# Propagation in seven chunks of 448 columns, with three quads of transposes in the next step's first row block

**Trace summary.** The page is one execution under the profiler, slowest core; times in us unless marked ns, Lnnn a source line. Parts: engine busy times, 40 slices in busy tenths (PEclk is TensorE's granted clock), DMA queues, the critical chain, the costliest instruction groups (busy, mean ns, idle before and its releaser), DMA issues. The chain is left out here.

```text
span 4180.2 us, 64992 instructions
## 1 busy us (share of the span) xinstructions
PE 3228.3 (77%) x17443; PEld 2200.8 (53%) x17443; DVE 2063.0 (49%) x6394; ACT 1049.9 (25%) x3183; POOL 1699.8 (41%) x1686
## 2 busy tenths in 40 slices
PE   3166666666667999999999999946877884788897
PEld 1155555555555444444444444424555664688886
DVE  3288777778883000000000000036888885677776
ACT  1133333333321000000000000025555552333332
POOL 1277777777771000000000000025666661577774
PEclk9566665665568999999999999976666556899999
DMA  8833333333324745674566456613222220545543
GB/s 320 274 106 101 101 101 101 101 101 101 101 81 164 285 179 187 220 254 181 188 224 251 177 188 231 235 45 81 66 66 65 66 64 3 159 136 137 137 136 95
DMA packets 274927, 606.91 MB, mean 145 GB/s; under 512 B 111496, under 2 KB 192062, under 8 KB 247262
## 3 DMA queue, kind: packets, MB, share of 16 engines
q1 hardware_dynamic: 193838, 433.09, 30.5%
q0 software_dynamic: 80448, 166.56, 15.0%
q10 hardware_dynamic: 576, 6.55, 0.4%
HBM read 546.93 MB, written 59.06 MB: 145 GB/s over the span
## 5 line engine op out<-in xcount | busy, mean ns | idle before, releaser
L1268 PE MATMUL prop_p_h<-prop_ring,all_acc 128*128 128x512 f32 (+1 forms) x2520 | 977.5, 547 | 0.0
L1268 PEld LDWEIGHTS prop_p_h<-prop_ring,all_acc 128*128 128x128 f32 x2520 | 449.1, 190 | 498.0 <-issue 497.4
L1295 DVE SCALAR_TENSOR_TENSOR all_acc<-prop_p_h,all_acc 128x512 f32<-128x512 f32 (+1 forms) x70 | 43.5, 622 | 1352.7 <-PE prop_p_h L1268 1352.7
L248 POOL MEMSET all_acc<- 128x13312 f32 (+1 forms) x3 | 28.0, 9342 | 1531.0 <-POOLq L65 1531.0
L1440 PE MATMUL tp_p_sum<-tp_pick,tp_msg 128*128 128x128 f32 x4160 | 491.0, 278 | 74.2 <-DVE tp_msg L1395 74.2
L1440 PEld LDWEIGHTS tp_p_sum<-tp_pick,tp_msg 128*128 128x128 f32 x4160 | 473.4, 192 | 92.2 <-issue 78.2
L624 POOL DMA_INDIRECT attn_gat<-scratch_kv_rows,all_index x416 | 420.3, 1010 | 230.1 <-issue 230.1
L624 POOL DMA_INDIRECT gat_gat<-scratch_xw_rows,all_index x416 | 399.1, 959 | 278.5 <-DVE gat_msg L806 131.4
L1344 POOL DMA_INDIRECT tp_gat<-scratch_tp_rows,all_index x416 | 423.1, 1017 | 166.0 <-issue 106.6
L614 POOL DMA_INDIRECT scratch_A<-attn_add,attn_to x416 | 409.4, 984 | 147.1 <-issue 147.1
L1306 ACT COPY all_acc<-prop_p_t 128x512 f32<-128x512 f32 (+1 forms) x70 | 37.8, 539 | 1365.9 <-PE prop_p_t L1233 1365.9
(11 more groups left out here) (245 smaller groups left out, 4979.8 us busy)
## 6 DMA issues: line engine op xcount, KB each, us to landing
prop_ring<-scratch_A SPq DMA_DIRECT2D x180, 1600.0 KB
scratch_A<-start_zeros SPq DMA_DIRECT2D x21, 1600.0 KB
attn_win<-scratch_q_rows SPq DMA_DIRECT2D x416, 64.0 KB
attn_key_row<-scratch_key SPq DMA_DIRECT2D x104, 256.0 KB
attn_gat<-scratch_kv_rows,all_index POOLq DMA_INDIRECT x416
scratch_A<-attn_add,attn_to POOLq DMA_INDIRECT x416
gat_gat<-scratch_xw_rows,all_index POOLq DMA_INDIRECT x416
gat_win<-scratch_dst_rows SPq DMA_DIRECT2D x416, 16.0 KB
```

What stands on the lines that cost most here:

```text
L248: nc.gpsimd.memset(area, 0.0).then_inc(cleaned, 1)
L1268: last = nc.tensor.matmul(p_h[:, a:z], h[:, k, :], rows[:, a:z], start=k == 0, stop=k == TAIL - 1)
L1295: nc.vector.scalar_tensor_tensor(ht[:, a:z], p_h[:, a:z], 1.0 - ALPHA, x01[:, a:z], ALU.mult, ALU.add).then_inc(evacuated, 1)
```

**Starting point.**

| what | value |
|---|---|
| median of three runs | 4177.86 us (4174.95 to 4179.28) |
| the profiled execution | 4181.94 us, span 4180.2 us |
| TensorE busy / its weight loads, whole span | 3228.3 us (77%) / 2200.8 us (53%) |
| DVE busy / ACT busy, whole span | 2063.0 us (49%) / 1049.9 us (25%) |
| mean granted TensorE clock, whole span | 0.806 |
| 1600 to 1742 us (inside the propagation): TensorE busy | 139.44 of 142.00 us, clock 0.99, DMA share 0.58 |
| matmuls of the propagation on the ring (L1268) | 2520, 977.5 us |
| matmuls of the propagation on kept blocks (L1268, first group) | 560, 232.9 us |

**Task.**

```python
def _spmm(edge_index, edge_vals, h, n_nodes):
    row, col = (edge_index[0], edge_index[1])
    msgs = edge_vals[:, None] * h[col]
    return jax.ops.segment_sum(msgs, row, num_segments=n_nodes)

def body(_, h):
    return (1.0 - ALPHA) * _spmm(edge_index, edge_vals, h, N_NODES) + ALPHA * x   # ALPHA = 0.1
return jax.lax.fori_loop(0, K_STEPS, body, x)                                     # K_STEPS = 10

x = _layernorm(x + _L1_gnn_ref(x, edge_index, edge_weight), axis=-1)
```

**Change tried.** The chunks become 448 columns wide (the seventh 437), each at the start of its own bank, while the first transposes of x still go by 512. The quads still span 512 columns, so a quad waits for the chunks that cover it. In the last row block quads 0 to 3 are transposed behind chunks 3 to 6; quads 4 to 6 go behind chunks 1, 3 and 5 of the first row block of the next step, and the step that follows the last has none. For the first step VectorE copies the last three quads of x to `ht` ahead of the loop, which takes the place of three ScalarE copies and of the transfer that doubled the tail's block.

```diff
-    CH = 512
+    BANK, CH = 512, 448
     chunks = [(k, min(k + CH, N)) for k in range(0, N, CH)]
+    wide = [(k, min(k + BANK, N)) for k in range(0, N, BANK)]
...
-        p_h = s.ps("p_h", [P, len(chunks) * CH])
+        p_h = s.ps("p_h", [P, len(chunks) * BANK])
+        p_chunk = [p_h[:, n * BANK:n * BANK + z - a] for n, (a, z) in enumerate(chunks)]
...
+        SOON = len(quads) - 3
+        back = list(range(SOON, len(quads))) + list(range(SOON))
...
             def flip_back(i, q):
                 a, z = quads[q]
-                pe.wait_ge(evacuated, (i + 1) * len(chunks) + (q + 1))
-                if q:
-                    pe.wait_ge(h_ready, (i + 1) * len(quads) + q)
+                needs = min(q + 2, len(chunks))
+                before = back.index(q)
+                if q >= SOON:
+                    pe.wait_ge(evacuated, i * len(chunks) + needs)
+                else:
+                    pe.wait_ge(evacuated, (i + 1) * len(chunks) + needs)
+                pe.wait_ge(h_ready, i * len(quads) + (SOON + before))
...
-                        last = nc.tensor.matmul(p_h[:, a:z], h[:, k, :], rows[:, a:z], start=k == 0,
+                        last = nc.tensor.matmul(p_chunk[n], h[:, k, :], rows[:, a:z], start=k == 0,
                                                 stop=k == TAIL - 1)
+                        if k == 0 and n in (1, 3, 5):
+                            flip_back(i, SOON + n // 2)
                         if k == TAIL - 1:
                             last.then_inc(block_done, 1)
-                            if n >= 2:
-                                flip_back(i, n - 2)
+                            if n >= 3:
+                                flip_back(i, n - 3)
...
-                for q in range(len(quads) - 2, len(quads)):
-                    flip_back(i, q)
...
                 dve.wait_ge(x_flipped, q + 1)
                 nc.vector.tensor_scalar(x01[:, a:z], p_h[:, a:z], ALPHA, None, ALU.mult).then_inc(x01_ready, 1)
+                if q >= SOON:
+                    nc.vector.tensor_copy(ht[:, a:z], p_h[:, a:z]).then_inc(x01_ready, 1)
+                if z == N:
+                    nc.vector.tensor_copy(ht[:, a + HALF:z + HALF], p_h[:, a:z]).then_inc(x01_ready, 1)
...
-                for q, (a, z) in enumerate(quads):
-                    act.wait_ge(flipped, i * len(quads) + (q + 1))
+                for n, q in enumerate(back):
+                    a, z = quads[q]
+                    act.wait_ge(flipped, i * len(quads) + (n + 1))
                     nc.scalar.copy(h[:, a:z, :], p_t[:, 0:z - a, :]).then_inc(h_ready, 1)
```

More of the change, by code:

```diff
@@ L1181, in propagate @@
     order = list(range(12)) + [TAIL] + list(range(12, TAIL))
-    CH = 512
+    BANK, CH = 512, 448
     chunks = [(k, min(k + CH, N)) for k in range(0, N, CH)]
-    assert (TAIL - KEEP) % SLOTS == 0 and N - TAIL * P <= HALF
-    pairs, spare = len(chunks) // 2, TAIL * P
+    wide = [(k, min(k + BANK, N)) for k in range(0, N, BANK)]
+    assert (TAIL - KEEP) % SLOTS == 0 and N - TAIL * P <= HALF and len(chunks) == len(wide)
+    pairs = len(chunks) // 2
+    spare = 2 * pairs * CH
     with Stage(nc, "prop") as s:
         kept = [s.sb(f"kept{k}", [P, NC])[:] for k in range(KEEP - 2)] + [c.acc[:, 3, 0:NC], c.den[:, 0:NC]]
-        tail = s.sb("tail", [P, pairs * CH + P])
+        tail = s.sb("tail", [P, (pairs + 1) * CH])
         ring = [s.sb(f"ring{k}", [P, NC]) for k in range(SLOTS)]
@@ L1192, in propagate @@
         ht, x01 = c.acc[:, 0, 0:NC], c.acc[:, 1, 0:NC]
-        p_h = s.ps("p_h", [P, len(chunks) * CH])
+        p_h = s.ps("p_h", [P, len(chunks) * BANK])
+        p_chunk = [p_h[:, n * BANK:n * BANK + z - a] for n, (a, z) in enumerate(chunks)]
         p_t = s.ps("p_t", [P, 4, P])
-        x_flipped, x01_ready, h_ready, evacuated, block_done, flipped, tail_in, doubled = (
-            s.sem(n) for n in ("x_flipped", "x01_ready", "h_ready", "evacuated", "block_done", "flipped", "tail_in",
-                               "doubled"))
+        x_flipped, x01_ready, h_ready, evacuated, block_done, flipped, tail_in = (
+            s.sem(n) for n in ("x_flipped", "x01_ready", "h_ready", "evacuated", "block_done", "flipped", "tail_in"))
         kept_in = [s.sem(f"kept_in{k}") for k in range(KEEP)]
@@ L1207, in _ @@
         def _(sp):
-            sp.dma_start(h[HALF:P, TAIL, :], c.x[0:HALF, TAIL, :]).then_inc(doubled, 16)
             for k in range(KEEP):
@@ L1214, in _ @@
                              by_pair[o]).then_inc(tail_in, 16)
-            sp.dma_start(tail[0:HALF, pairs * CH:], A[TAIL][0:HALF, spare:]).then_inc(tail_in, 16)
+            sp.dma_start(tail[0:HALF, pairs * CH:pairs * CH + N - spare], A[TAIL][0:HALF, spare:N]).then_inc(tail_in, 16)
             for k in range(SLOTS):
@@ L1240, in _ @@
                 last.then_inc(x_flipped, 1)
-            pe.wait_ge(h_ready, len(quads))
-            pe.wait_ge(x01_ready, len(quads))
+            pe.wait_ge(x01_ready, len(wide) + 4)
             with pe.Fori(0, STEPS) as i:
@@ L1246, in _ @@
                         pe.wait_ge(tail_in, 48)
-                        pe.wait_ge(doubled, 16)
                         pe.wait_ge(h_ready, i * len(quads) + len(quads))
@@ L1251, in _ @@
                             at = n // 2 * CH
-                            nc.tensor.matmul(p_h[:, a:z], h[own, TAIL, :], tail[own, at:at + z - a], start=False,
+                            nc.tensor.matmul(p_chunk[n], h[own, TAIL, :], tail[own, at:at + z - a], start=False,
                                              stop=False)
@@ L1278, in _ @@
                         pe.sem_inc(used[slot], 1)
-                for q in range(len(quads) - 2, len(quads)):
-                    flip_back(i, q)
         @block.vector
         def _(dve):
-            nc.vector.memset(ht[:, N:NC], 0.0)
-            for q, (a, z) in enumerate(chunks):
+            nc.vector.memset(ht[:, N:TAIL * P + HALF], 0.0)
+            nc.vector.memset(ht[:, N + HALF:NC], 0.0)
+            for q, (a, z) in enumerate(wide):
                 dve.wait_ge(x_flipped, q + 1)
                 nc.vector.tensor_scalar(x01[:, a:z], p_h[:, a:z], ALPHA, None, ALU.mult).then_inc(x01_ready, 1)
+                if q >= SOON:
+                    nc.vector.tensor_copy(ht[:, a:z], p_h[:, a:z]).then_inc(x01_ready, 1)
+                if z == N:
+                    nc.vector.tensor_copy(ht[:, a + HALF:z + HALF], p_h[:, a:z]).then_inc(x01_ready, 1)
             dve.sem_inc(evacuated, len(chunks))
@@ L1291, in _ @@
                     dve.wait_ge(block_done, i * len(chunks) + (n + 1))
[L1292 to L1295, removed]
+                    if z == N:
+                        own = slice(TAIL * P, N)
+                        nc.vector.scalar_tensor_tensor(ht[:, TAIL * P + HALF:N + HALF], p_chunk[n][:, TAIL * P - a:N - a],
+                                                       1.0 - ALPHA, x01[:, own], ALU.mult, ALU.add)
+                    nc.vector.scalar_tensor_tensor(ht[:, a:z], p_chunk[n], 1.0 - ALPHA, x01[:, a:z], ALU.mult,
                                                    ALU.add).then_inc(evacuated, 1)
@@ L1299, in _ @@
         def _(act):
-            for a, z in quads:
-                own = slice(0, HALF if a == TAIL else P)
-                nc.scalar.copy(h[own, a:z, :], c.x[own, a:z, :]).then_inc(h_ready, 1)
+            for a, z in quads[0:SOON]:
+                nc.scalar.copy(h[:, a:z, :], c.x[:, a:z, :]).then_inc(h_ready, 1)
             with act.Fori(0, STEPS) as i:
-                for q, (a, z) in enumerate(quads):
-                    act.wait_ge(flipped, i * len(quads) + (q + 1))
+                for n, q in enumerate(back):
+                    a, z = quads[q]
+                    act.wait_ge(flipped, i * len(quads) + (n + 1))
                     nc.scalar.copy(h[:, a:z, :], p_t[:, 0:z - a, :]).then_inc(h_ready, 1)
```

**Forecast.** TensorE's passes were taken to set the time in the propagation stage. Row blocks 31, nine borders 42 and the last step 3, less 1 for copies, gave 75 us saved: 4102 us, range 4088 to 4120.

**After the run.** Run time went down by 1.5%.

The changed kernel takes 4116.03 us, median of four runs (4108.88 to 4118.41), against 4178.57 us, the median of four runs of the kernel before: a ratio of 0.9849, 95% interval 0.9832 to 0.9866, or 62.5 us less. Single runs of one kernel spread over some 10 us, so the parts are read from the traces.

A forecast was written before the change was run, and what follows sets the result against it.

The forecast's parts named there:

- Row blocks: Full row blocks inside a step: two 53-column passes cannot hide weight loads; even chunks take 5.37 to 5.24 us, 31 us in all.
- The clock: Start of a step after the border: the clock falls after the idle stretch, 1.7 of the border's 8.1 us.
- The border as a whole: Between two steps: a cost of 8.1 us becomes 3.4 us; nine borders give 42 us.
- a refill: At the border: the remaining 0.4 of its 8.1 us before the change, nothing charged after it.
- the turns: At the border: transposes alternate with ScalarE's copy over the single bank, 1.39 us a turn, 6.0 us extra.
- The tail: Half-height tail block: a lone 437-column pair replaces a 53-column one and a pair's difference is gained back; no change.
- the copies ahead of the loop: Before the first step: three extra VectorE copies may cost 1 us.
- the end of the last step: After the last row block of the last step: its final three quads fall away, saving 3 us.
- a slower kernel: Whole kernel: the change makes it slower; chance 0.02.

**Why the prediction was right, and where its sum was not.**

The forecast was 4102 us, 75 us less; 62.5 came, or 68.2 in the propagation stage by the two traces.

The main cause of the gain has two parts, each shown by a kernel that made it alone. The narrower chunks by themselves brought the kernel from 4178.7 to 4145.0 us, though some 5 us of that came because the clock held at three of its nine borders; moving the transposes by itself brought it to 4147.2. Per step, 7.0 us are gained: 3.1 in the row blocks, 4.2 at the border between two steps (what a step takes beyond its 24 full row blocks and the tail block), and -0.3 in the tail.

**Row blocks: right in size, loose in its reason.** The forecast said that two passes of 53 columns cannot hide their weight loads, and that this costs 0.13 us a block, 31 us in all. The traces have 5.243 us a block instead of 5.373, 31 us over 240 blocks. The forecast also set the pass of 0.37 us against the 0.19 us which the record of a load shows. As a condition that was too strict: with a last chunk of 149 columns the passes last 0.125 us and nothing stalls. What sets a short pass seems by the traces to be the 0.11 us that each 53-column pass took (0.22 us for two), not the 0.19 of a load's record; that it is the load, and not another fixed cost of a short pass, no run here separates.

**The clock: right.** Of the 8.1 us of a border before, 1.7 are in the forecast the price of a clock that falls after the idle stretch: the first passes of the next step come 0.86 us apart instead of 0.43. Before, the granted clock is 0.50 in the first 2 us of the step looked at, and 0.58 or 0.59 over the first 4 us of each of the nine steps that follow a border; afterwards it is 1.00. Filling the waits of the old kernel with transposes that serve nothing kept the clock at 1.00 and gave 1.61 us a step with nothing else changed; with the chunks alone, periods whose border kept the clock were 1.6 us shorter than those whose border lost it.

**The border as a whole: right mechanism, too generous.** 8.1 us were to become 3.4; the border took 7.9 before and takes 3.7 after, so nine borders give 38 us, not 42. The two terms of the 3.4 came as said: from the first eviction to the next step's first load pass 6.9 us, where the six remaining chunks need 4.5, which leaves 2.4; and nine moved transposes at 0.11 us are 1.0. What the forecast dropped is a refill: the remaining 0.4 us of its 8.1 (6.0 for the turns, 1.7 for the clock) were charged to the border before and nothing to the one after. No run shows that term. By difference, 0.3 us are left of the border before (7.9 less 6.0 and 1.6) and 0.3 of the one after (3.7 less 2.4 and 1.0); that either rest is refill was not shown. The 2.4 us hold four turns between transposes and ScalarE's copy, a little quicker than assumed (1.33 us, not 1.39), and a stretch behind the last transposes in which TensorE stands still, 0.28 us by its matmuls and 0.49 by its weight loads; what causes that stretch was not tried.

**The tail: wrong.** The forecast said "no change": a lone pair of 437 columns was to be paid back by shorter pairs. By its own rates this does not hold: three pairs of passes at 0.75 us instead of 0.86 save 0.3 us, while the lone pair takes 0.73 us instead of 0.22, so 0.2 us more were due. Besides, the first load of the tail's 64-row weights, and the first of 128 rows behind it, start 0.83 and 0.82 us after the load before them instead of 0.37. The measured 3.39 us are 0.4 more than these passes, 0.2 on either side of the tail, and with chunks of 496 and 149 it is 0.4 again (3.14 against 2.74); in the kernel before, 3.07 us were 0.3 more. Whether the other height of the weights is the reason was not tried alone. In all, the tail takes 3 us more over ten steps.

**The first step: left out.** It too pays for three quads between its first chunks, about 1 us (from its first pass to its first eviction it gained 1.8 us, where its blocks and tail are worth 2.8); the copies ahead of the loop, for which 1 us was set aside, cost almost nothing (7.8 us from the first transposes to the first pass instead of 7.7). At the end of the last step about 3 us are saved, as said.

These terms take 75 to 68 us: 4 less at the borders, 3 in the tail, 1 in the first step, and 1 more for the copies. The rest, down to 62.5, is no effect of the change that the traces show: outside the stage the profiled run of the changed kernel took 1.4 us longer, and the profiled run of the kernel before was 3.4 us above its median, that of after 0.9 below.

The forecast left a chance of 0.02 to a slower kernel, and nothing points that way: from 1340 to 2660 us of the changed kernel TensorE is busy for 1317.6 of 1320 us, and its granted clock there is 1.00.

**What to carry to other kernels.**

Split the columns so that the last pass is no shorter than the 0.11 us that a pass of 53 columns took here. By the measured rate of 0.84 ns a column that is an estimated 130 float32 columns at a granted clock of 1.00; the shortest pass that was run without a stall has 149. Even chunks are one way, and 496 with 149 did as well (4118.34 us against 4116.03). Move work that alternates with another engine over one buffer into the next stretch of long matmuls: here that alone took 4.0 us off a step, and with it went the half-speed start that followed the idle border, worth 1.6 us a step. Count a partial block by its lone pieces: here its pairs shrank with the chunk from 0.86 to 0.75 us, but the piece without a partner grew from 0.22 to 0.73.

**What the runs showed of the hardware that was not expected.**

- The record of a weight load of the propagation reads 0.19 us, yet two passes of 0.125 us (149 columns), each with its load, followed each other without a gap. That of a transpose's load reads 0.14 us, yet six in a row took 0.69 us, 0.11 or 0.12 each.
- The same idle border lowered the clock at some steps and not at others: to 0.57 to 0.65 over about 4 us at six of nine in the kernel with the chunks alone, which cost it 1.6 us each, and to 0.58 or 0.59 at all nine in the kernel before.
- Where the kernel goes from weights of 128 rows to the tail's weights of 64, and where it goes back, about 0.2 us are left over by difference (the tail takes 3.39 us, its passes 3.0), while between 128-row weights behind passes of 448 columns nothing is (14 passes in 5.243 us, 0.84 ns a column throughout).
- Fifteen needless transposes a step made the kernel before 12.3 us faster, as the clock stayed at 1.00 over its borders.
